# Squares divided anew, gate products of 384 columns, and a recurrence end in another order

### What does this kernel compute?

```python
h = layernorm(table[ids])
k, v, sr = n @ Wk_a.T, n @ Wv_a.T, sigmoid(n @ Wr_a.T)      # n = affine layernorm of h
y = bi_wkv(decay / T, first / T, k, v)                      # forward and backward decayed sums
x = h + sr * y @ Wo_a.T
n = affine layernorm of x
kf = square(relu(n @ Wk_f.T))                               # 512 x 768
x = x + sigmoid(n @ Wr_f.T) * (kf @ Wv_f.T)                 # gate: 512 x 192
h0 = table[ids] + x
out = h0 + gelu(layernorm(h0) @ W_in.T + b_in) @ W_out
```

### Which lines change?

The squares of half 0 all go to GpSimd. In half 1 the even ones stay there, and VectorE makes the odd ones from the rectified chunk in SBUF times the chunk as it stands in PSUM, which keeps the bank until then. On GpSimd the low part of in_w is split around mix1, and the second residual comes behind the squares. A gate tile is now three products, two of them of 384 columns (weights' high and low part side by side), in a bank of its own; ScalarE copies the second group of 192 columns to SBUF, VectorE adds it to the first, and ScalarE takes Tanh of two tiles later. At the recurrence's end three things change places: VectorE's scan_den(1), ScalarE's S_centre weight and TensorE's add of the A_centre weight. The declarations of the new buffer and semaphores are left out below.

```diff
     OUTS = ["attn0", "attn1", "attn2", "attn3", "chan0", "chan1", "chan2", "chan3"]
     FREED = ["attn2", "attn3", "attn0", "attn1", "chan0", "chan1", "chan2", "chan3"]
-    RING_ORDER = ([f"kf0.{m}" for m in range(NH)] + ["gate0"] + [f"kf1.{m}" for m in range(NH)] + ["gate1"]
+    RING_ORDER = ([f"kf0.{m}" for m in range(NH)] + ["gate0", "gate1"] + [f"kf1.{m}" for m in range(NH)] + ["gate2", "gate3"]
                   + [f"in0.{m}" for m in range(NH)] + [f"in1.{m}" for m in range(NH)])
...
             kind, _, m = event.partition(".")
             h = int(kind[-1])
+            if event[:3] == "kf1" and int(m) % 2:
+                return dve_squared, int(m) // 2 + 1
             if kind[:2] == "kf":
...
             if kind[:2] == "in":
                 return gelu_ready, h * NH + int(m) + 1
-            return gate_ready, h + 1
+            return gate_sum_ready, h + 1
...
             def square(h):
-                for m in range(0, NH, 2):
+                for m in range(0, NH, 1 + h):
                     pool.wait_ge(relu_ready, h * NH + m + 1)
                     x = hid[:, m, half(h)]
-                    g.tensor_tensor(x, x, x, ALU.mult).then_inc(even_ready, 1)
+                    g.tensor_tensor(x, x, x, ALU.mult).then_inc(pool_squared, 1)
...
             low_part(rf_w, raw_rf, rf_high, rf_low, 1)
             inv_sqrt("mix0")
+            pool.wait_ge(normed_ready, nth(LN, "mix0"))
+            low_part(in_w, raw_in, in_high, in_low, 0)
             inv_sqrt("mix1")
             square(0)
-            second_residual()
-            low_part(in_w, raw_in, in_high, in_low, 0)
             low_part(in_w, raw_in, in_high, in_low, 1)
             square(1)
+            second_residual()
             inv_sqrt("ffn0")
...
                 a.activation(bank, bank, ACT.Exp, scale=-1.0).then_inc(inv_ready, 1)
+            def gate_parts(h):
+                for j in (2 * h, 2 * h + 1):
+                    event = f"gate{j}"
+                    act.wait_ge(ring_filled, nth(RING_ORDER, event))
+                    a.activation(gate_part[:, j, :], ring_bank(event)[:, C:2 * C], ACT.Identity)\
+                        .then_inc(gate_part_ready, 1)
+            def open_gate(h):
+                act.wait_ge(gate_sum_ready, 2 * h + 2)
+                g = gate[:, 2 * h:2 * h + 2, :].rearrange("p j c -> p (j c)")
+                a.activation(g, g, ACT.Tanh, scale=0.5).then_inc(gate_ready, 1)
             def take_ring(event):
...
                 act.wait_ge(ring_filled, nth(RING_ORDER, event))
                 bank = ring_bank(event)
-                if event[:4] == "gate":
-                    a.activation(gate[:, 2 * h:2 * h + 2, :].rearrange("p j c -> p (j c)"), bank[:, 0:2 * C],
-                                 ACT.Tanh, scale=0.5).then_inc(gate_ready, 1)
-                    return
                 m = int(event[-1])
...
             take(rA[:], rec_a, func=ACT.Tanh, scale=0.5)
             decay_factors(2)
-            weights("S_centre")
             act.wait_ge(value_rec_filled, 1)
             take(vS[low, :], value_rec_b[low])
             take(vS[up, :], value_rec_b[low, ::-1])
+            weights("S_centre")
             weights("S")
...
             for m in range(4, NH):
                 take_ring(f"kf0.{m}")
-            take_ring("gate0")
+            gate_parts(0)
             for m in range(NH):
                 take_ring(f"kf1.{m}")
-            take_ring("gate1")
+            open_gate(0)
+            gate_parts(1)
+            open_gate(1)
             split_high("ffn0")
...
                 variances(f"mix{h}", last)
-            def square(h):
+            def square_odd():
                 for m in range(1, NH, 2):
-                    dve.wait_ge(relu_ready, h * NH + m + 1)
-                    x = hid[:, m, half(h)]
-                    v.tensor_tensor(x, x, x, ALU.mult).then_inc(odd_ready, 1)
+                    dve.wait_ge(relu_ready, NH + m + 1)
+                    x = hid[:, m, half(1)]
+                    v.tensor_tensor(x, x, ring_bank(f"kf1.{m}")[:, 0:HT], ALU.mult).then_inc(dve_squared, 1)
+            def gate_sum(j):
+                bank = ring_bank(f"gate{j}")
+                dve.wait_ge(gate_part_ready, j + 1)
+                v.tensor_tensor(gate[:, j, :], bank[:, 0:C], gate_part[:, j, :], ALU.add).then_inc(gate_sum_ready, 1)
...
             scan_num(0)
             common_maximum_s()
+            scan_den(1)
             weight_argument("S")
-            scan_den(1)
             scan_den(2)
...
             doubled_residual(1)
             split_low("mix1")
-            square(0)
-            square(1)
+            gate_sum(0)
+            gate_sum(1)
+            square_odd()
             channel_mix(0)
+            gate_sum(2)
+            gate_sum(3)
             normalise("ffn0")
...
             def gate_rows(h):
-                event = f"gate{h}"
-                free_ring(event)
-                for i in range(2):
-                    c = slice((2 * h + i) * P, (2 * h + i + 1) * P)
-                    o = ring_bank(event)[:, i * C:(i + 1) * C]
-                    mm(o, act_a[:, 0, c], rf_w[:, 0, :], start=True, stop=False)
-                    mm(o, act_a[:, 0, c], rf_w[:, 1, :], start=False, stop=False)
-                    mm(o, act_a[:, 1, c], rf_w[:, 0, :], start=False, stop=False)
-                    mm(o, act_b[:, c], rf_w[:, 2, :], start=False, stop=False)
-                    ins = mm(o, act_b[:, c], rf_w[:, 3, :], start=False, stop=True)
-                ins.then_inc(ring_filled, 1)
+                for j in (2 * h, 2 * h + 1):
+                    c = slice(j * P, (j + 1) * P)
+                    free_ring(f"gate{j}")
+                    o = ring_bank(f"gate{j}")
+                    mm(o[:, 0:2 * C], act_a[:, 0, c], rf_w[:, 0:2, :], start=True, stop=False)
+                    mm(o[:, 0:C], act_a[:, 1, c], rf_w[:, 0, :], start=False, stop=False)
+                    mm(o[:, 0:2 * C], act_b[:, c], rf_w[:, 2:4, :], start=False, stop=True).then_inc(ring_filled, 1)
...
                 def squared(m):
-                    return (odd_ready if m % 2 else even_ready), h * NH // 2 + m // 2 + 1
+                    if h == 0:
+                        return pool_squared, m + 1
+                    return (dve_squared, m // 2 + 1) if m % 2 else (pool_squared, NH + m // 2 + 1)
...
             pe.wait_ge(prod_ready, nth(POOL_PRODUCTS, "F_den"))
             add(den_bank["A"], eye, st_den[:, 0, :], first=True)
+            pe.wait_ge(w_ready, nth(WEIGHTS, "A_centre"))
+            add(den_bank["A"], eye, weight[:, WEIGHTS.index("A_centre"), :])
             pe.wait_ge(prod_ready, nth(POOL_PRODUCTS, "F_num"))
             numerator_a(st_num[:, 0, :])
-            pe.wait_ge(w_ready, nth(WEIGHTS, "A_centre"))
-            add(den_bank["A"], eye, weight[:, WEIGHTS.index("A_centre"), :])
             pe.wait_ge(prod_ready, nth(POOL_PRODUCTS, "G_den"))
```

More of the change, by code:

```diff
@@ L97, in tower @@
         gate = sb("gate", [P, NT, C])
+        gate_part = sb("gate_part", [P, NT, C])
         normed = sb("normed", [P, NT, C])
@@ L168, in tower @@
                                                            sem("gate_ready"), sem("gelu_ready"))
-        even_ready, odd_ready = sem("even_ready"), sem("odd_ready")
+        pool_squared, dve_squared = sem("pool_squared"), sem("dve_squared")
+        gate_part_ready, gate_sum_ready = sem("gate_part_ready"), sem("gate_sum_ready")
         last_filled = sem("last_filled")
```

### What does the profiler show before the change?

One profiled execution on the slowest core, in us unless ns is written; L12 is line 12 of the kernel. 1 busy time (PEld: TensorE's weight loads), 2 busy tenths in 40 slices (PEclk: granted clock), 3 DMA queues, 4 the chain that ended last, 5 costly groups with the idle time before them and its releaser, 6 DMA issues.

```text
span 76.9 us, 1100 instructions; the slowest of 8 cores (76.1 to 76.9 us)
## 1 busy us (share of the span) xinstructions
PE 68.5 (89%) x365; PEld 54.5 (71%) x365; DVE 50.9 (66%) x124; ACT 40.9 (53%) x81; POOL 35.1 (46%) x39
## 2 busy tenths in 40 slices
PE   0199979999999899999999999999779999999960
PEld 0177745444443554779669999999579989999950
DVE  3440576969999999977988699999539536001110
ACT  6001006788999999999287786202030871770000
POOL 1088584049999989450307389992300300000000
PEclk9999999999999999999999999999999999999999
DMA  0965009799995000000000000000000000200111
GB/s 1 51 208 111 11 19 216 240 247 245 318 267 201 5 0 0 0 0 9 0 0 0 4 0 9 0 0 0 0 0 0 0 0 0 60 0 0 51 51 51
DMA packets 2581, 4.56 MB, mean 59 GB/s; under 512 B 640, under 2 KB 1607, under 8 KB 2576
## 3 DMA queue, kind: packets, MB, share of 16 engines
q1 hardware_dynamic: 2384, 4.40, 22.6%
q0 software_dynamic: 192, 0.10, 0.9%
HBM read 4.40 MB, written 0.39 MB: 62 GB/s over the span
## 4 chain that ended last, share of the span: by engine, by line
PE 44%; DVE 21%; POOL 12%; issue 9%; ACT 7%; DMA 2%; POOLq 0%; DVEq 0%
PE ps L1025 13%; DVE hid L727 9%; PE ps L925 8%; POOL h L311 4%; PE ps L992 3%; POOL rstd L259 2%; DMA ids<-in_ids 2%; PE ps L921 2%; PE ps L919 2%; PE ps L916 2%; PE ps L917 2%; PE ps L922 2%; PE ps L908 2%; DVE stats L526 2%; POOL st_num L293 2%
## 5 line engine op out<-in xcount | busy, mean ns | idle before, releaser
L942 PE MATMUL ps<-still 128*128 128x512 f32 x27 | 10.3, 530 | 3.5 <-DVE still L769 3.5
L942 PEld LDWEIGHTS ps<-still 128*128 128x128 f32 x27 | 6.7, 257 | 5.2 <-DVE still L769 3.5
L266 POOL TENSOR_TENSOR ln_rstd<-ln_arg,minus_half 128x2 f32<-128x2 f32 x4 | 2.9, 724 | 13.6 <-DVE ln_arg L547 13.6
L1025 PE MATMUL ps<-vf_w,hid 128*128 128x192 f32 x48 | 8.3, 326 | 0.0
L442 ACT ACTIVATE hid<-ps,vecs 128x256 f32<-128x256 f32 x12 | 5.7, 475 | 4.7 <-PE ps L922 3.5
L1025 PE MATMUL ps<-out_w,hid 128*128 128x192 f32 x48 | 8.1, 326 | 0.0
L1025 PEld LDWEIGHTS ps<-out_w,hid 128*128 128x128 f32 x48 | 7.8, 190 | 0.0
L1025 PEld LDWEIGHTS ps<-vf_w,hid 128*128 128x128 f32 x48 | 7.7, 190 | 0.0
L727 DVE TENSOR_TENSOR hid<-hid 128x256 f32<-128x256 f32 x6 | 7.4, 1298 | 0.0
L762 DVE TENSOR_TENSOR resid<-ps,resid 128x192 f32<-128x192 f32 x4 | 1.4, 358 | 9.0 <-PE ps L1025 9.0
L311 POOL DMA_INDIRECT h<-in_table,rows x4 | 4.2, 1056 | 3.9 <-issue 3.9
(11 more groups left out here) (174 smaller groups left out, 190.8 us busy)
## 6 DMA issues: line engine op xcount, KB each, us to landing
raw_kf<-in_w_kf SPq DMA_DIRECT2D x2, 384.0 KB, 4.5
raw_in<-in_w_in SPq DMA_DIRECT2D x1, 768.0 KB, 9.1
vf_w<-in_w_vf SPq DMA_DIRECT2D x1, 576.0 KB, 11.1
out_w<-in_w_out SPq DMA_DIRECT2D x1, 576.0 KB, 12.0
qkv_w<-in_w_qkv SPq DMA_DIRECT2D x1, 416.0 KB
out<-resid SPq DMA_DIRECT2D x4, 96.0 KB, 1.7
wo_w<-in_w_wo SPq DMA_DIRECT2D x1, 288.0 KB, 6.0
raw_rf<-in_w_rf SPq DMA_DIRECT2D x1, 192.0 KB, 5.6
```

What stands on the lines that cost most here:

```text
L942: mm(bank, still[:, 0:P], still[:], start=True, stop=True)
L1025: ins = mm(o, hid[:, m, j * P:(j + 1) * P], w[:, m, :], start=(m == 0), stop=(m == NH - 1))
```

### What were the times without the change?

| what | value |
|---|---|
| median of 3 runs | 78.53 us (78.47 to 78.66) |
| profiled execution: its own time / span of the slowest core | 79.0 us / 76.9 us |
| spans of the 8 cores, granted clock | 76.1 to 76.9 us, 1.000 on all |
| busy: TensorE / VectorE / ScalarE / GpSimd | 68.5 / 50.9 / 40.9 / 35.1 us |
| chain that ended last: TensorE / VectorE / GpSimd | 44% / 21% / 12% |
| of the chain: VectorE squares (L727) | 9.5% |
| chain: the last two squares | from 50.43 us, 1.58 us |
| chain: transposes of ffn0 (L908) begin | 56.20 us |
| chain: TensorE from there to the last add | until 74.42 us |

### What did the forecast say?

Behind 56.2 us TensorE was taken to bound the kernel, unchanged, so ffn0's earlier transposing counts. Tile 1's gate 1.0 us earlier, reaching the end whole, with about nothing from the recurrence, gave 77.5 us, range 76.9 to 78.1 us.

### Faster or slower?

Change in run time: -0.91%.

The kernel went from 78.53 us (median of 20 runs) to 77.83 us (20 runs, 77.47 to 78.53): ratio 0.9909, 95% interval 0.9889 to 0.9930, so 0.71 us faster, between 0.55 and 0.87 us. The profiled execution of after took 77.84 us; its slowest core spans 76.0 us, and the granted clock is 0.995 to 1.000 on all cores.

A forecast was written before the change was run, and what follows sets the result against it.

The forecast's parts named there:

- VectorE's squares set the end before, and moving three of them away frees the path: Before ffn0's transposes: VectorE's last three squares (3.54 us) delay tile 1's gate; with three squares moved, TensorE sets its start.
- The other squares read PSUM, which makes them quick: VectorE's three remaining squares read one operand from PSUM; VectorE is then idle before tile 1's product is there.
- Shorter gate products bring 0.12 us: First gate products on TensorE: 0.9 us instead of 1.09 us; about 0.12 of the 0.2 us arrives, for want of a bank.
- The gate begins at once behind its product: Tile 1: product done at about 52.1, gate begins at 52.13 instead of 53.11, 1.0 us earlier.
- The recurrence's end gives about nothing: Recurrence's end: the last four adds of S_num need VectorE's product, ending at 32.44, so the reordering gains about nothing.
- moves no part of VectorE's chain: Recurrence's end: filling TensorE's earlier gap leaves VectorE's chain where it is, a gain of about nothing.
- From there to the end everything keeps its length: Behind tile 1's gate: statistics, GpSimd's power and normalising keep their lengths, so the whole 1.0 us reaches the end.
- GpSimd's queue might be too long: Ahead of ffn0's power: stretched GpSimd squares free the queue at about 56 us, not 53.7; time near 79.7 us.

### Why was the prediction right, and which terms were off?

The prediction was 77.5 us (76.9 to 78.1), and 77.83 us was measured: the way and the main mechanism held, and the gain was 0.7 us where 1.0 us was forecast.

*VectorE's squares set the end before, and moving three of them away frees the path.* Right, and it is the main cause of the measured 0.71 us. With the division of squares alone the kernel took 77.81 us against 78.57 us, 0.57 us less (0.40 to 0.74), and the stretch from the first transpose of mix0 to that of ffn0 fell from 18.15 us to 17.36 us, 0.79 us; with the whole change it is 17.38 us. VectorE now waits 0.80 us for the product of tile 1 instead of coming 0.91 us late. Six squares took VectorE 7.41 us before, two of them 2.0 us each while GpSimd split in_w.

*The other squares read PSUM, which makes them quick.* They are quick, 0.42 us each, but that decides nothing: with both operands read from SBUF again the squares took 1.39, 0.83 and 0.52 us, and the stretch from mix0 to ffn0 was 17.39 us and the time 77.80 us, as with the whole change (17.38 us, 77.83 us). The Trainium skill (SBUF — State Buffer, SBUF: two separate sides) says that a VectorE instruction with two SBUF inputs and a GpSimd instruction that reads SBUF lock each other out. The traces agree: GpSimd's three squares went from 1.75 us to 2.30 us beside such squares of VectorE.

*Shorter gate products bring 0.12 us.* This term was wrong; it was 0. From the transposes of mix0 to the first product with vf_w it took 10.08 us before and 10.10 us after. The six products were about 0.9 us long, as estimated, but the chunk behind them waits until ScalarE has taken the fifth chunk of half 0 out of the bank that it needs, and its second product follows 0.22 us behind the first instead of 0.14 us: 1.26 us from the first gate product to the chunk's second product, 1.23 us before. That the bank is the reason is read from the trace, where the chunk starts as that Relu ends; no run had the bank free earlier. The second set of gate products shortens work behind which TensorE waits anyway for the normalised rows of ffn0, 0.34 us with short and 0.15 us with long ones. Alone, on the kernel before, the new gate products made it 0.43 us slower (79.00 us against 78.57 us): their two sums stand in front of VectorE's squares, which begin 0.89 us later.

*The gate begins at once behind its product.* The gate of tile 1 was forecast about 0.05 us behind its product and came 0.11 us behind. With the 0.12 us above, this is the difference between the forecast 1.0 us and the 0.78 us by which that gate came earlier, counted from the transposes of mix0. Behind it the lengths were kept: the stretch to the transposes of ffn0 gained 0.77 us in all, and TensorE was through with tile 2 before the normalised rows came, as forecast.

*The recurrence's end gives nothing, since VectorE sets it.* That TensorE's filled gap is worth nothing was right; that nothing else moves was not: the step that failed is "moves no part of VectorE's chain". VectorE's own reordering puts a scan between the common maximum of slot S and the argument that reads it, and VectorE's four steps from there take 3.50 us instead of 3.63 us. With the reorderings of the recurrence alone the kernel took 78.40 us against 78.57 us (ratio 0.9979, 0.9956 to 1.0002, not clear of zero); the stretch from the common maximum to the recurrence's product zB, which holds those four steps, is 8.49 us instead of 8.62 us on the median core.

*From there to the end everything keeps its length.* True up to the last add (18.23 us before and after), false behind it. The forecast had no term for the end barrier, in which GpSimd takes the other engines' signals and releases them; it grew by 0.37 us, and GpSimd's program has four more instructions. Four idle memsets on GpSimd, added to the kernel before, lengthen it as much. In the time they cost 0.16 us (-0.04 to 0.36).

*GpSimd's queue might be too long.* It was not: GpSimd had been idle for 3.79 us when ffn0's power came. Even with VectorE's squares reading SBUF, which stretched GpSimd's three squares beside them to 2.30 us, it had been idle for 3.25 us.

Together: 0.77 + 0.14 - 0.16 = 0.75 us, against 0.71 us measured (0.55 to 0.87). The last two terms were not forecast and nearly cancel, which is luck. So 0.2 us of the forecast's error of 0.3 us is the gate's start, and the rest is within the interval.

### What carries over to other kernels?

Where an engine works through a queue and a waiting product is ready long before it, take work out of that queue before you make the work of the others shorter; being through a little before the product comes is enough, and what is saved beyond that was worth nothing here. A shorter product counts only if the next one's bank is free by then, and helper steps it brings may land in front of the very work that sets the end. On an engine that works in program order, put an independent step between a step and the one that reads its result; here one such place was worth 0.13 us.

### What did the runs show of the hardware that was not expected?

The length of an engine's program can move the end of the kernel without any of its work. GpSimd's barrier at the end took 0.08 us with 61 recorded instructions, 0.45 us with 65 and 0.08 us with 77, and a load of 8 KB on the instruction queue moved from 1.9 us behind the span's end to 0.6 us behind it and then to 42 us into the run. The counts were changed by memsets that nobody waits for, so both depend on the length of GpSimd's program. What the barrier waits for stays open: the load is recorded only 0.6 us after the span's end, when the barrier is over, so the barrier does not wait for that transfer. Sixteen instructions more made the kernel before faster, if at all, by up to 0.5% (0.9949 to 0.9999). The Trainium skill (Runtime: NRT & Kernel Launch, Instruction fetch mechanics) says that the sequencer fetches the next block of instructions while it works through the current one, and that crossing a block is mostly hidden. In the middle of the run the traces agree: with sixteen more, GpSimd's three squares around the load at 42 us start 0.92 and 2.01 us apart, as in the kernel before. That the 0.37 us at the end have to do with such a fetch is not shown.

A late second load of the first weights (kf) goes with a longer recurrence on the core concerned. In the kernel with the gate products alone, ScalarE began to split that load at 16.79 us on core 2 and at 15.29 to 16.27 us on the others; the exponential of the decay factors for the last slot then began 1.01 us behind the common maximum instead of 0.43 to 0.60 us. Core 2 took 9.11 us from the common maximum to zB, where the other cores took 8.61 to 8.70 us, and it was the slowest core of that profile (77.1 us, the others 76.4 to 76.7 us).
